# The second expert layer as one 32-bit product in place of three 16-bit products

**Trace summary.** One profiled execution on the slowest core, in us unless ns is written; L12 is line 12 of the kernel. 1 busy time (PEld: TensorE's weight loads), 2 busy tenths in 40 slices (PEclk: granted clock), 3 DMA queues, 4 the chain that ended last, 5 costly groups with the idle time before them and its releaser, 6 DMA issues.

```text
span 426.8 us, 7024 instructions
## 1 busy us (share of the span) xinstructions
PE 329.9 (77%) x2575; PEld 185.0 (43%) x2575; DVE 318.6 (75%) x380; ACT 193.0 (45%) x214; POOL 194.6 (46%) x96
## 2 busy tenths in 40 slices
PE   3789999395998799797784946778966797659745
PEld 3364665351366365465661422344422443235313
DVE  3523655879862864937669896889999999997993
ACT  1022243041676476667636454254655255524610
POOL 0001101100385596769552644265566646663660
PEclk9979999655799899999989896599999899988986
DMA  8999790000000000000000000000000000001001
GB/s 179 213 214 214 145 172 3 0 0 0 2 2 2 0 1 0 0 0 2 3 2 0 0 2 1 0 2 2 25 2 0 0 25 0 0 0 26 0 0 26
DMA packets 19752, 13.48 MB, mean 32 GB/s; under 512 B 9781, under 2 KB 19318, under 8 KB 19732
## 3 DMA queue, kind: packets, MB, share of 16 engines
q1 hardware_dynamic: 19132, 12.89, 15.3%
q10 hardware_dynamic: 600, 0.31, 0.4%
HBM read 12.14 MB, written 1.05 MB: 31 GB/s over the span
## 4 chain that ended last, share of the span: by engine, by line
issue 34%; DVE 24%; PE 24%; POOL 12%; DMA 2%; ACT 2%; ACTq 1%; POOLq 0%; DVEq 0%
PE ps L1195 5%; PE ps L1379 5%; DVE KB L803 5%; POOL xs L1006 4%; POOL QB L1001 4%; DVE mpart L715 3%; PE ps L1360 3%; DVE KA L800 3%; POOL xs L984 3%; PE ps L1396 2%; DMA qcol<-negmask_dram 2%; DVE mpart L690 2%; DVE xs L906 2%; DVE QA L800 2%; PE ps L1209 2%
## 5 line engine op out<-in xcount | busy, mean ns | idle before, releaser
L1001 POOL TENSOR_TENSOR QB<-xs,QA 128x1024 f16<-128x1024 f32 x32 | 74.6, 2331 | 79.3 <-DVE QA L800 79.3
L538 ACT ACTIVATE xs<-ps,b_sb 128x1024 f32<-128x1024 f32 x64 | 69.0, 1110 | 69.7 <-PE ps L1360 52.6
L803 DVE TENSOR_TENSOR KB<-xs,KA 128x1024 f16<-128x1024 f32 x32 | 92.2, 2880 | 1.1
L984 POOL TENSOR_TENSOR xs<-xs 128x1024 f16<-128x1024 f32 x32 | 69.6, 2192 | 44.5 <-ACT xs L470 42.0
L1379 PE MATMUL ps<-QA,parts 128*64 128x512 f16 x128 | 42.9, 420 | 24.5 <-DVE KB L803 15.0
L961 POOL TENSOR_TENSOR stats<-stats,minus_half 128x8 f32<-128x8 f32 (+2 forms) x9 | 14.3, 1592 | 79.1 <-DVE stats L611 79.0
L467 ACT ACTIVATE xs<-ps 128x1024 f16<-128x1024 f32 x32 | 32.5, 1017 | 24.9 <-PE ps L1195 24.2
L1379 PE MATMUL ps<-KA,parts 128*64 128x512 f16 x128 | 43.2, 422 | 0.0
L1360 PE MATMUL ps<-FA,WA 128*128 (+1 forms) x128 | 42.4, 416 | 1.0 <-ACT xs L538 1.0
L1360 PE MATMUL ps<-FA,WB 128*128 (+1 forms) x128 | 41.0, 404 | 0.0
L1051 PE MATMUL ps<-xs,G 128*128 (+2 forms) x96 | 35.4, 521 | 2.8 <-SPq L365 1.7
(11 more groups left out here) (197 smaller groups left out, 654.2 us busy)
## 6 DMA issues: line engine op xcount, KB each, us to landing
xs<-x_dram SPq DMA_DIRECT2D x6, 1024.0 KB, 13.5
xs<-x_dram SPq DMA_DIRECT2D x4, 512.0 KB, 11.5
w1f<-w_dram SPq DMA_DIRECT2D x2, 512.0 KB, 6.1
out_dram<-h_tok SPq DMA_DIRECT2D x3, 256.0 KB
wf_sb<-wf_dram SPq DMA_DIRECT2D x1, 630.0 KB
xs<-x_dram SPq DMA_DIRECT2D x8, 64.0 KB, 13.0
KA<-ktab_dram SPq DMA_DIRECT2D x4, 128.0 KB, 2.9
w_sb<-w_dram SPq DMA_DIRECT2D x1, 512.0 KB, 8.3
```

The lines of the kernel that those rows point to most:

```text
L538: nc.scalar.activation(hid[:, x % 4, :], banks(2 * (x % 2), 2), ACT.Gelu, bias=b1_sb[:, n:n + 1], scale=1.0 / WSCALE).then_inc(gelu_done, 1)
L803: nc.vector.tensor_tensor(low(x), hid[:, x % 4, :], high(x), ALU.subtract).then_inc(h_lo[1], 1)
L984: nc.gpsimd.tensor_tensor(Plo[:, t % PART_RING, :], P32[:, t % P_RING, :], Phi[:, t % PART_RING, :], ALU.subtract).then_inc(plo_done, 1)
L1001: nc.gpsimd.tensor_tensor(low(x), hid[:, x % 4, :], high(x), ALU.subtract).then_inc(h_lo[0], 1)
```

**Old kernel.**

| What | Before |
|---|---|
| time, median of 3 | 431.12 us |
| profiled execution, span | 426.8 us |
| TensorE busy | 329.9 us (77%) |
| VectorE busy | 318.6 us (75%) |
| ScalarE busy | 193.0 us (45%) |
| GpSimd busy | 194.6 us (46%) |

**Reference program.**

```python
def _L0_ffn_ref(x, Wg, bg, W1, b1, W2, b2):
    xf = x.reshape(-1, D)                                # D = 64
    top_w, top_i = jax.lax.top_k(xf @ Wg + bg, 2)
    top_w = jax.nn.softmax(top_w, axis=-1)
    w_dense = jnp.sum(one_hot(top_i, E) * top_w[..., None], axis=1)
    out = jnp.zeros_like(xf)
    for e in range(E):                                   # E = 8
        h = jax.nn.gelu(xf @ W1[e] + b1[e], approximate=False)   # 256 wide
        out = out + w_dense[:, e:e + 1] * (h @ W2[e] + b2[e])
    return out
```

**Patch.** The Gelu output is no longer split. `outputs` takes `hid` and `w2_sb` in 32 bits, in one product for each tile and half; the split of W2, the functions `split` and `split_low` and their semaphores go. A Gelu now waits for the outputs that read its place in the ring, where it waited for the low part. In the first batch one spread of the gate weights (`S3`) moves behind the outputs of its turn, and one scale on ScalarE falls away. The core of the diff:

```diff
             def gelu(b, x):
                 if not (isinstance(b, int) and b == 0 and x < 4):
-                    act.wait_ge(h_lo[x % 2], b * (HT // 2) + x // 2 - 1)
+                    before = x // 2 - 2
+                    act.wait_ge(pair_done if before % 2 else first_done, b * PAIRS + before // 2 + 1)
...
-            def split(b, x):
-                dve.wait_ge(gelu_done, b * HT + x + 1)
...
-                nc.vector.tensor_copy(high(x), hid[:, x % 4, :]).then_inc(h_hi, 1)
-                if x % 2 == 1:
-                    dve.wait_ge(h_hi, b * HT + x + 1)
-                    nc.vector.tensor_tensor(low(x), hid[:, x % 4, :], high(x), ALU.subtract).then_inc(h_lo[1], 1)
...
-            def split_low(b, x):
-                pool.wait_ge(h_hi, b * HT + x + 1)
-                nc.gpsimd.tensor_tensor(low(x), hid[:, x % 4, :], high(x), ALU.subtract).then_inc(h_lo[0], 1)
...
             def outputs(b, u):
-                for o in range(2):
-                    pe.wait_ge(h_lo[o], b * (HT // 2) + u + 1)
+                pe.wait_ge(gelu_done, b * HT + 2 * u + 2)
...
-                    for g, (W, part) in enumerate(((W2A, high), (W2B, high), (W2A, low))):
-                        for o in range(2):
-                            x = 2 * u + o
-                            last = nc.tensor.matmul(ps[64 * o:64 * o + 64, 4 + k, :], W[:, tile_at(x), :], part(x)[:, 512 * k:512 * k + 512],
-                                                    start=(u % 2 == 0 and g == 0), stop=(u % 2 == 1 and g == 2))
+                    for o in range(2):
+                        x = 2 * u + o
+                        last = nc.tensor.matmul(ps[64 * o:64 * o + 64, 4 + k, :], w2_sb[:, tile_at(x), :], hid[:, x % 4, 512 * k:512 * k + 512],
+                                                start=(u % 2 == 0), stop=(u % 2 == 1))
```

More of the change, by code:

```diff
@@ L89, in build @@
         wqk_sb = sb("wqk_sb", [D + 1, 128])
-        W2A, W2B = (parts[:, SEQ // 2 * k:SEQ // 2 * (k + 1)].bitcast(F16).rearrange("p (n d) -> p n d", d=D) for k in range(2))
         wv_sb = sb("wv_sb", [D + 1, D])
@@ L103, in build @@
         KB = sb("KB", [128, COLS], F16)
-        Hh, Hl = ([t[:, 0:4 * SEQ].rearrange("p (r n) -> p r n", r=4) for t in pair] for pair in ((QA, KA), (QB, KB)))
         qtab_sb = sb("qtab_sb", [128, SEQ + B])
@@ L242, in build @@
         first_done = sem("first_done")
[L243 to L246, removed]
         pair_done = sem("pair_done")
@@ L303, in build @@
         LAST_SIDE = ("class scores", "T0", "T1", "T2", "G0", "class sums")
[L307 to L315, removed]
+        BEFORE = {1: ("W0",), 2: ("S0",), 3: ("W2",), 4: ("S1",), 5: ("G1",), 6: ("S2",), 7: ("W4",)}
+        AFTER = {2: ("W1",), 3: ("T3",), 4: ("T4",), 5: ("hidden",), 6: ("W3",), 7: ("S3", "outputs")}
         def tile_at(x):
@@ L446, in _ @@
             nc.scalar.activation(WA[:, :], w1f[:, 0:E * H], ACT.Copy, scale=WSCALE).then_inc(w1_hi, 1)
-            act.wait_ge(tok_done, B)
-            nc.scalar.activation(W2A, w2_sb[:, :, :], ACT.Copy, scale=WSCALE).then_inc(w2_hi, 1)
             act.wait_ge(gate_w_landed, 64)
@@ L512, in copy_spread @@
                     act.wait_ge(term_ready, 2 * (b * PAIRS + p - 1))
-                nc.scalar.activation(wspread[:, p % 2, :], banks(6, 2), ACT.Copy, scale=1.0 / WSCALE).then_inc(spread_copied, 1)
+                nc.scalar.activation(wspread[:, p % 2, :], banks(6, 2), ACT.Copy).then_inc(spread_copied, 1)
             def gate_exponentials(q):
@@ L813, in _ @@
             nc.vector.tensor_tensor(B2B[:, :], b2f[:, :], B2A[:, :], ALU.subtract).then_inc(b2_lo, 1)
-            dve.wait_ge(w2_hi, 1)
-            nc.vector.scalar_tensor_tensor(W2B, w2_sb[:, :, :], WSCALE, W2A, ALU.mult, ALU.subtract).then_inc(w2_lo, 1)
             dve.wait_ge(emb_done, B)
@@ L861, in _ @@
             norm_centre(N2 + B - 1, h_tok[:, (B - 1) * TILES:ALL, :], 128, TILES + 1)
-            split(0, 0)
-            split(0, 1)
             gate_weights(0)
@@ L909, in experts @@
                 for u in range(HT // 2):
-                    more = u < HT // 2 - 1 or not last
-                    if more:
-                        split(b, 2 * u + 2)
                     if u == 0 and not first:
@@ L917, in experts @@
                         term(b, u // 2 - 1)
-                    if more:
-                        split(b, 2 * u + 3)
                     if first and u == 0:
@@ L1006, in add_term, with experts @@
                 nc.gpsimd.tensor_tensor(esum, esum, eterm, ALU.add).then_inc(sum_ready, 1)
[L1008 to L1019, removed]
+            def experts(b, first=False):
+                if first:
+                    rstd(N2 + B - 1, 128, TILES + 1)
+                else:
+                    add_term(b - 1, PAIRS - 1)
+                for p in range(1, PAIRS - 1):
+                    add_term(b, p)
             experts(0, first=True)
-            with pool.Fori(1, B - 1) as b:
+            with pool.Fori(1, B) as b:
                 experts(b)
-            experts(B - 1, last=True)
         @block.tensor
@@ L1433, in _ @@
             pe.wait_ge(ffn_w_landed, 80)
-            pe.wait_ge(w2_lo, 1)
             pe.wait_ge(exp_done, B * TILES + SCORE_RING)
```

**After the run.** New time over old: 1.044, so slower.

The kernel after takes 454.52 us (median of 4 runs, 450.24 to 461.18) against 432.45 us before (median of 4, 429.21 to 439.48): a ratio of 1.044, 95% interval 1.031 to 1.058. It is slower. Some executions of a kernel fall into a slower state (here two of the four after and one of the four before), and the ratio leaves them out: 450.5 against 431.4 us in the mean, 19 us more.

A forecast was written before the change was run, and what follows sets the result against it. VectorE bounds the kernel before; afterwards the ring's loop does: eight loops of 6.05 us plus 1.5 of fold, 50 us a batch against 42.8. Three batches +21, first +5, tail -3: about 454, predicted 455 us, 80% range 436 to 493.

The forecast's parts named there:

- What bounds the kernel before: Expert stage before the change: VectorE sets the pace, busy 29.83 of 30.00 us, while TensorE is busy 22.86.
- The main cause: Expert stage: the ring stays; Gelus wait for second-layer products, first-layer products for Gelus; this loop sets the pace, 6.05 us.
- How long the products last: Four 32-bit second-layer products for two tiles: 2.2 us if partly overlapped, taken as likelier than 3.5 us in a row.
- the rival: Second-layer products run in a row, 3.5 us: about 7.3 us each loop, near 490 us; no separate chance given.
- The regular turn: Loop for two tiles: Gelus 2.25, first-layer products 0.9, hand-overs 0.5, spread 0.2, second-layer products 2.2; 6.05 us.
- The fold: Once a batch: some 1.5 us of the fold that the waits do not hide.
- The sum: Whole kernel: three batches +21 us, the first about +5, the tail -3, so about 454 us; predicted 455.
- the tail: End of the kernel: 3 us less, without a 3.2 us subtraction.
- The first batch: First batch of the expert stage: about +5 us.
- The way to the other side: Products pair fully (1.8 us), first batch gains several us: about 428 us, not slower; faster by over 2% had 0.06.

**Why the prediction was right, and which of its terms were wrong.**

The prediction was 455 us with a range of 436 to 493, slower with a chance of 0.81. Measured: 454.5 us against 432.5 before, a ratio of 1.044 or 19 us (450.5 against 431.4 us in the runs that the ratio compares).

**What bounds the kernel before: right.** VectorE was busy 29.83 of 30.00 us in the expert stage, with the casts and the subtraction of the Gelu output. After the change it was busy 1.29 of 15.00 us.

**The main cause: right in what sets the pace, wrong in where the time is lost.** The prediction said that the ring of four Gelu tiles then becomes the pace: a Gelu waits for the second-layer products that read its place, and the next first-layer products wait for the Gelu. The trace of after shows this loop, 1.89 us of products, 1.12 us of Gelu, 2.04 us of first-layer products, 5.13 us a turn (5.62 with a spread of the gate weights). But a regular turn of the kernel before took as long, 5.38 and 5.54 us. So the loop swallows all that the missing split should have given, and the extra time lies in the turn with the fold and in the first batch. With a ring of eight tiles in place of four and all else as in the kernel after, the kernel took 385.6 us, 11% less than before the change (ratio 0.890, 0.883 to 0.897), with turns of 3.70 and 4.13 us and TensorE busy 29.96 of 30.00 us. So the main cause of the measured loss is the ring of four, closed between TensorE and ScalarE: with eight tiles, and the same 32-bit products, the loss turns into a gain of 11%.

**How long the products last, and whether that counts: half right.** The prediction gave the four 32-bit products of a turn 2.2 us, partly overlapped; 3.5 us in a row was the rival. They took 1.89 us. With both tiles of a pair sent to the same 64 partitions the four took 3.59 us, and each turn grew by the same 1.7 us; this kernel took 517.7 us. So the two halves run fully side by side, as the 16-bit ones did (twelve in 1.42 us). The Trainium skill says in "TensorE: Matmul & The Clock Gate", section "Part 3: Packing small matmuls — row/col tiling", that products into different column groups run at the same time; it measures that for narrow products without naming 32 bits, and the trace here agrees for 32 bits. The Trainium skill's "FP8 and Floating Point Precision", section "TensorE Precision Notes", gives a true 32-bit product four passes through the array. The rows here agree: 0.89 us for 512 columns of 32 bits in the embedding, against 0.21 us from the start of one 16-bit product of 512 columns to the next.

**The regular turn: mis-sized.** The prediction put it at 6.05 us, two Gelus and half of the first-layer products (3.15), the second-layer products (2.2), hand-overs (0.5) and a share of the spread (0.2). It was 5.13 without and 5.62 with a spread, 5.4 in the mean. Of the gap, 0.3 us are the products, and 0.4 us the hand-overs, which measured 0.08; the Gelu and the first-layer products behind it took 3.16, as forecast.

**The fold: mis-sized the other way, and this step failed.** The fold adds the two halves together once a batch; the prediction gave it 1.5 us beyond the waits. The turn with the fold took 12.7, 11.1 and 12.7 us, 5.7 to 7.3 more than a regular one. The copy that the fold needs stands in ScalarE's order behind two Gelus, and these wait for the ring; so TensorE stood idle for 3.1 us. Its granted clock then fell to 0.52 (1.2 GHz) for the fold and the first-layer products behind it; in the turn of 11.1 us it fell only 1.5 us into the fold. With that copy moved ahead of the two Gelus the kernel took 439.7 us (1.9% above before, where the change alone is 4.4% above), and the fold turns took 6.2 us at a clock of 1.00. By these ratios the copy's place is worth some 11 us; the profiled spans say 16 (448.4 to 432.3), but that execution was the fastest of its kernel. The two errors nearly cancel in a batch: 8 turns of 6.05 and 1.5 make 50 us, and seven of 5.4 and one of 11.1 or 12.7 make 48.9 and 50.5, where 48.9 and 50.6 were measured.

**The sum: met by luck.** The forecast was +21 us for the last three batches, +5 for the first and -3 for the tail, together +23, with 42.8 us for a batch before, which from fold to fold took 43.8 and 44.4. In the profiled executions they were +11.3 us for two batches from fold to fold, -2.5 for all that comes behind the last fold in the loop, +17.4 for the first batch with a fold in it and -4.6 ahead of the stage, together +21.6. The direction follows from the loop; that the time was met within 5 us is luck.

**What the kernel before did at the fold: overlooked.** It stood there too (11.65 us, its clock at 0.50), but its next turns took 3.68, 3.25 and 3.8 us, since VectorE had worked ahead; over one batch from fold to fold VectorE was busy 43.51 of 43.90 us, so TensorE's stand cost it next to nothing. After the change the turns behind a fold took 5.61, 5.13 and 5.62 us: in a loop of TensorE and ScalarE that waits for the products themselves nothing is made ahead, and the wait is lost for good.

**The first batch: direction right, size wrong.** I had +5 us. From the first second-layer product to the end of the first fold the kernel after took 82.0 us against 64.6. The fold in it took 12.7 us against 7.9. Most other turns took 8 to 11 us; before the change, with the same side work, they took 4 to 10. In them TensorE waits some 16 us in all for copies of transposes and spreads that ScalarE does behind ring-bound Gelus. With a ring of eight this stretch took 51.0 us. The runs show that the ring is behind it; they do not split it by kind of copy.

**The way to the other side.** Its condition came true: the products did pair almost fully (1.89 us for the 1.8 named). The time did not follow, since the first batch lost 17 us where this way had it gain. Its 428 us does not come out of its terms either: a turn of 5.65 us makes 46.7 us a batch, 12 more in three, and with 3 less in the tail that is 440, so the first batch would have had to gain 12 us and not several.

**How the loss divides.** With three 16-bit products on the same waits (the product with the rest of the Gelu output replaced by a repeated one) the kernel took 437.0 us, 1.2% above the kernel before (interval 0.4 to 2.0%). So without the longer products about 14 of the 19 us go, but only because the loop passes them on one for one; even without them, a kernel with no split of the Gelu output left on VectorE or GpSimd gained nothing. The 14 us and the 11 us of the moved copy were each measured alone and are not shares of one sum; a kernel with both was not run.

**What to carry to other kernels.**

Before taking work from a full engine, draw the loop that its buffers close: which tile must be free, who frees it, and how often each engine stands in one turn. If the turn without the engine is as long as the engine's own work was, the work is free to remove and gives nothing, until the ring is deeper. Then look for the one long turn, here the fold: an engine that had work ahead of it used to catch it up, and a closed loop does not. And the freed buffers may be just the ones to deepen it with, as here from four to eight tiles (450.5 to 385.6 us). In such a loop, look also at copies that stand in an engine's order behind instructions that wait for the ring.

**What the runs showed of the hardware that I had not expected.**

- 32-bit products into the lower and the upper 64 partitions run fully side by side: four of 512 columns took 1.89 us, and 3.59 us when both tiles went to the same 64 partitions.
- An idle time of 3.1 us ahead of the fold was followed by 7.0 us at a granted clock of 0.52 (1.2 GHz), and the same fold took 4.4 in place of 2.5 us; with the first-layer products behind it, the indirect cost was about as large as the wait. At another fold the same 3.1 us were followed by 1.5 us at 1.00 and 4.5 us at 0.62.
